# Random-feature attention: where the squared norms of a token group are made among the projections

**Trace summary.** The page is one execution under the profiler, slowest core; times in us unless marked ns, Lnnn a source line. Parts: engine busy times, 40 slices in busy tenths (PEclk is TensorE's granted clock), DMA queues, the critical chain, the costliest instruction groups (busy, mean ns, idle before and its releaser), DMA issues. The chain is left out here.

```text
span 3072.8 us, 45299 instructions
## 1 busy us (share of the span) xinstructions
PE 2439.1 (79%) x16658; PEld 1686.4 (55%) x16658; DVE 1669.5 (54%) x2338; ACT 986.2 (32%) x1447; POOL 609.4 (20%) x344
## 2 busy tenths in 40 slices
PE   2989999768963199998048888897887599989799
PEld 2668888645853198987013334343333356667466
DVE  6236777343665011111238999999999454456311
ACT  3113444123430022222025455554553111134111
POOL 0000000000112500000704555555556100001000
PEclk7777888788985599999568988989898776679799
DMA  6001222224330455654202322222222011123000
GB/s 231 0 8 31 40 40 38 51 64 139 89 144 24 115 172 168 173 171 119 73 18 70 89 83 89 86 87 83 83 90 96 27 47 57 52 72 90 7 16 21
DMA packets 218400, 242.38 MB, mean 79 GB/s; under 512 B 64226, under 2 KB 160994, under 8 KB 216291
## 3 DMA queue, kind: packets, MB, share of 16 engines
q1 hardware_dynamic: 212164, 228.59, 25.1%
q0 software_dynamic: 6144, 12.59, 1.4%
HBM read 177.49 MB, written 54.00 MB: 75 GB/s over the span
## 5 line engine op out<-in xcount | busy, mean ns | idle before, releaser
L1671 POOL TENSOR_TENSOR s_hs<-s_hs,s_Cs 128x1536 f32<-128x1536 f32 x128 | 439.6, 3435 | 411.6 <-DVE s_banks L1731 411.6
L1941 PE MATMUL s_banks<-s_hs,ident 128*128 128x512 f32 x768 | 407.3, 674 | 84.0 <-POOL s_hs L1671 63.8
L1737 DVE TENSOR_TENSOR_SCAN s_hs<-s_dA,s_banks 128x1536 f32<-128x1536 f32 x128 | 429.3, 3354 | 34.1 <-ACT s_dA L1844 20.0
L1941 PEld LDWEIGHTS s_banks<-s_hs,ident 128*128 128x128 f32 x768 | 159.2, 215 | 313.4 <-issue 214.1
L859 POOL TENSOR_TENSOR h<-h,x 128x192 f32<-128x192 f32 x64 | 37.6, 588 | 1321.1 <-DVE x L978 877.1
L1512 PE MATMUL e_H<-e_sT,e_w 96*128 96x256 f32 x936 | 236.6, 382 | 5.2 <-DMA e_b<-in_eb 5.2
L1455 ACT ACTIVATE e_hT<-e_H,e_w 128x256 f32<-128x256 f32 x234 | 111.0, 474 | 382.6 <-PE e_H L1512 382.6
L1404 DVE TENSOR_SCALAR e_sT<-e_T,cols 96x256 f32<-96x256 f32 x78 | 38.6, 535 | 324.9 <-PE e_T L1491 324.9
L1505 PE MATMUL e_O<-e_w,e_hT 128*128 128x192 f32 x936 | 192.0, 330 | 0.0
L1512 PEld LDWEIGHTS e_H<-e_sT,e_w 96*128 96x128 f32 x936 | 173.6, 191 | 21.0 <-DMA e_b<-in_eb 5.7
L1505 PEld LDWEIGHTS e_O<-e_w,e_hT 128*128 128x128 f32 x936 | 157.6, 190 | 18.4 <-ACT e_hT L1455 8.1
(11 more groups left out here) (357 smaller groups left out, 4251.2 us busy)
## 6 DMA issues: line engine op xcount, KB each, us to landing
s_Bs<-scan_rows SPq DMA_DIRECT2D x128, 256.0 KB, 3.6
s_Cs<-scan_rows SPq DMA_DIRECT2D x128, 256.0 KB, 3.3
e_w<-in_e SPq DMA_DIRECT2D x39, 579.0 KB, 5.4
e_w<-in_e SPq DMA_DIRECT2D x39, 576.0 KB, 4.8
xin<-in_patches SPq DMA_DIRECT2D x8, 1536.0 KB, 8.5
query_key_rows<-a_qkT SPq DMA_DIRECT2D x8, 1152.0 KB, 7.0
a_qk<-query_key_rows SPq DMA_DIRECT2D x32, 288.0 KB, 3.3
query_key_rows<-m_qkT SPq DMA_DIRECT2D x8, 1152.0 KB, 6.2
```

The costliest lines, as they stand in the source:

```text
L1671: nc.gpsimd.tensor_tensor(by_chunk(hs[:, r]), by_chunk(hs[:, r]), Cs[:, k].broadcast_to([P, IC, GT]), ALU.mult).then_inc(s_hc, 1)
L1737: nc.vector.tensor_tensor_scan(hs[:, s % HR], dA[:, p], U, 0.0, ALU.mult, ALU.add).then_inc(s_scan, 1)
L1941: mm = nc.tensor.matmul(Y[:, i, :], c.ident[:, :], hs[:, s % HR, i * GT:(i + 1) * GT], start=(s == 0), stop=(s % STATES == STATES - 1))
```

**Timings so far.**

| what | value |
|---|---|
| median of three runs | 3095.36 us (3073.83 to 3111.4) |
| profiled execution | 3074.47 us, span 3072.8 us |
| granted clock over the span | 0.825 of full |
| TensorE matmul busy | 2439.1 us, 79% |
| VectorE busy | 1669.5 us, 54% |
| ScalarE busy | 986.2 us, 32% |
| GpSimd busy | 609.4 us, 20% |

**Computes.**

```python
q, k, v = (split_heads(x @ W + b) for W, b in ((Wq, bq), (Wk, bk), (Wv, bv)))   # 12 heads of 16

def _softmax_kernel(data, proj):            # proj: 128 x 16
    data = data / sqrt(sqrt(16))
    data_dash = einsum('blhd,md->blhm', data, proj)
    diag_data = sum(square(data), axis=-1, keepdims=True) / 2     # the squared norms
    stab = max(data_dash, axis=-1, keepdims=True)
    return ratio * (exp(data_dash - diag_data - stab) + EPS)

q_prime, k_prime = _softmax_kernel(q, proj), _softmax_kernel(k, proj)
kvs = einsum('blhm,blhd->bhmd', k_prime, v)
attention = einsum('blhm,bhmd->blhd', q_prime, kvs) / den[..., None]
```

**Change tried.** A group's 16 norm matmuls are no longer made behind its own values. They are cut into four parts of four, and part `i` of the group before is made behind part `i` of the projections of the present group; the last group's norms follow at the end. The transposes of the next group move from behind the fourth part to behind the second. TensorE waits at the start of a group for the copies of the values of the group before (`s_va`), and ahead of the values for the copies of the norms (`s_normsd`). ScalarE waits for a part's norms before it writes the squares of that part anew.

```diff
@@ VectorE
                     nc.vector.tensor_scalar(qk_all[:, i, bass.ds(g * GT, GT)], Q[0:DC, i, :], 1.0, None,
                                             ALU.mult).then_inc(s_qs, 1)
+                if inner(g) or g > 0:
+                    norms(g - 1)
                 for a in range(2):
                     dve.wait_ge(s_v, g * 2 + a + 1)
...
+            def norms(g):
+                dve.wait_ge(s_norms, g * 4 + 4)
+                for a in range(2):
                     nc.vector.tensor_scalar(diag[:, bass.ds(g * TPG + 2 * a, 2), :, :].rearrange("p j k h -> p (j k h)"),
-                                            diag_ps(a), 1.0, None, ALU.mult).then_inc(s_va, 1)
+                                            diag_ps(a), 1.0, None, ALU.mult).then_inc(s_normsd, 1)
@@ ScalarE
             def group(g, b, last=False):
-                if inner(g) or g > 0:
-                    act.wait_ge(s_v, g * 2)
                 for i in range(4):
+                    if inner(g) or g > 0:
+                        act.wait_ge(s_norms, (g - 1) * 4 + i + 1)
                     act.wait_ge(s_qs, g * 4 + i + 1)
                     nc.scalar.activation(sq[:, i, :], Q[0:DC, i, :], ACT.Square).then_inc(s_sq, 1)
-                    if i == 2 and not last:
+                    if i == 1 and not last:
                         turned(g + 1, 1 - b)
@@ TensorE
+            def norms(i):
+                for a in range(2):
+                    for jj in range(2):
+                        j = 2 * a + jj
+                        at = (jj * 2 + i // 2) * HEADS
+                        o = diag_ps(a)[:, at:at + HEADS].rearrange("p (b c r) -> p b c r", b=3, c=2)[:, :, i % 2, :]
+                        mm = nc.tensor.matmul(o, sq[:, i, j * P:(j + 1) * P], blk, start=True, stop=True)
+                mm.then_inc(s_norms, 1)
+
             def group(g, b, last=False):
                 pe.wait_ge(s_xT, g * 2 + 2)
                 if inner(g) or g > 0:
                     pe.wait_ge(s_sq, g * 4)
+                    pe.wait_ge(s_va, g * 2)
                 for i in range(4):
                     w = (wq if i < 2 else wk)[:, :, (i % 2) * DC:(i % 2 + 1) * DC]
                     nc.tensor.matmul(Q[0:DC, i, :], w[:, 0, :], xT[:, b, 0, :], start=True, stop=False)
                     nc.tensor.matmul(Q[0:DC, i, :], w[0:DC, 1, :], xT[0:DC, b, 1, :], start=False, stop=True).then_inc(s_q, 1)
-                if not last:
-                    turn(g + 1, 1 - b)
+                    if inner(g) or g > 0:
+                        norms(i)
+                    if i == 1 and not last:
+                        turn(g + 1, 1 - b)
                 if inner(g) or g > 0:
-                    pe.wait_ge(s_va, g * 4)
+                    pe.wait_ge(s_normsd, g * 2)
...
-                pe.wait_ge(s_sq, g * 4 + 4)
-                for a in range(2):
-                    for jj in range(2):
-                        j = 2 * a + jj
-                        for kind in range(2):
-                            for cc in range(2):
...
-                                mm = nc.tensor.matmul(o, sq[:, 2 * kind + cc, j * P:(j + 1) * P], blk, start=True, stop=True)
                     mm.then_inc(s_v, 1)
```

More of the change, by code:

```diff
@@ L361, in performer @@
         s_n, s_T, s_xT, s_q, s_qs, s_sq, s_v, s_va, s_ready = [sem(x) for x in ("n", "T", "xT", "q", "qs", "sq", "v", "va", "ready")]
+        s_norms, s_normsd = sem("norms"), sem("normsd")
         s_lq, s_lv = [sem("lq0"), sem("lq1")], [sem("lv0"), sem("lv1")]
@@ L382, in inner, with groups @@
             return not isinstance(t, int)
+        def groups(eng, group):
+            group(0, 0)
+            group(1, 1)
+            with eng.Fori(1, GROUPS // 2 - 1) as i:
+                for b in range(2):
+                    group(i * 2 + b, b)
+            group(GROUPS - 2, 0)
+            group(GROUPS - 1, 1, last=True)
         @block.sync
@@ L450, in group @@
                         V[:, a, 0:2 * D].rearrange("p (j h d) -> p j h d", j=2, d=DH), 1.0, None, ALU.mult).then_inc(s_va, 1)
+            def norms(g):
+                dve.wait_ge(s_norms, g * 4 + 4)
+                for a in range(2):
                     nc.vector.tensor_scalar(diag[:, bass.ds(g * TPG + 2 * a, 2), :, :].rearrange("p j k h -> p (j k h)"),
-                                            diag_ps(a), 1.0, None, ALU.mult).then_inc(s_va, 1)
+                                            diag_ps(a), 1.0, None, ALU.mult).then_inc(s_normsd, 1)
             rows(0, 0)
[L455 to L460, removed]
+            groups(dve, group)
+            norms(GROUPS - 1)
+            dve.wait_ge(s_va, GROUPS * 2)
+            dve.wait_ge(s_normsd, GROUPS * 2)
             dve.wait_ge(s_qs, GROUPS * 4)
@@ L507, in group @@
             def group(g, b, last=False):
-                if inner(g) or g > 0:
-                    act.wait_ge(s_v, g * 2)
                 for i in range(4):
+                    if inner(g) or g > 0:
+                        act.wait_ge(s_norms, (g - 1) * 4 + i + 1)
                     act.wait_ge(s_qs, g * 4 + i + 1)
                     nc.scalar.activation(sq[:, i, :], Q[0:DC, i, :], ACT.Square).then_inc(s_sq, 1)
-                    if i == 2 and not last:
+                    if i == 1 and not last:
                         turned(g + 1, 1 - b)
             turned(0, 0)
[L517 to L521, removed]
+            groups(act, group)
             def step(t, p):
@@ L573, in group @@
                         nc.tensor.matmul(o, xT[:, b, 0, j * P:(j + 1) * P], wv[:, 0, :], start=True, stop=False)
-                        nc.tensor.matmul(o, xT[0:DC, b, 1, j * P:(j + 1) * P], wv[0:DC, 1, :], start=False, stop=True)
-                pe.wait_ge(s_sq, g * 4 + 4)
-                for a in range(2):
-                    for jj in range(2):
-                        j = 2 * a + jj
-                        for kind in range(2):
-                            for cc in range(2):
-                                at = (jj * 2 + kind) * HEADS
-                                o = diag_ps(a)[:, at:at + HEADS].rearrange("p (b c r) -> p b c r", b=3, c=2)[:, :, cc, :]
-                                mm = nc.tensor.matmul(o, sq[:, 2 * kind + cc, j * P:(j + 1) * P], blk, start=True, stop=True)
+                        mm = nc.tensor.matmul(o, xT[0:DC, b, 1, j * P:(j + 1) * P], wv[0:DC, 1, :], start=False, stop=True)
                     mm.then_inc(s_v, 1)
             turn(0, 0)
[L587 to L591, removed]
+            groups(pe, group)
+            pe.wait_ge(s_sq, GROUPS * 4)
+            pe.wait_ge(s_va, GROUPS * 2)
+            for i in range(4):
+                norms(i)
             pe.wait_ge(s_ready, 2)
```

**Effect.** Change in run time: -0.63%.

The changed kernel takes 3072.12 us, the median of 18 runs (3057.32 to 3086.1), the kernel before 3088.74 us over 18 runs taken beside them. The ratio is 0.9937, with a 95% interval of 0.9915 to 0.9958: faster by 0.4 to 0.9%, 13 to 26 us. The forecast was 3089 us, 6 us under the 3095.36 us that three runs of the kernel before had given. The unaltered changed kernel, measured again with the experiments, gave 0.9959 (0.9933 to 0.9985). Over all fast runs, 30 of the changed kernel and 47 of the one before (a 48th, 3114.72 us at a lower granted clock, was slow), the means are 3073.5 us and 3088.7 us, 15.1 us apart, with a standard error of 2.2 us.

The account below looks back on a forecast made before the run. TensorE, gapless in the projection stage, sets its end. Clock minus 3.2 us and waits plus 2.1 give 1.1 us less a group, 8 us over seven, minus about 1 for the tail: 7 of 3095; forecast 3089 us, range 3070 to 3114.

Parts of the forecast that it names:

- the clock holds: Projection stage: with norm matmuls in fours behind 512-column projection pairs, the clock stays up in most groups, minus 3.2 us a group.
- what the low clock costs: Projection stage: about 3.0 us a group lost on the next group's projections, with the slower norms about 3.2 us.
- the two new waits: TensorE's path in each group: waits for the copies of V and of the norms, together plus 2.1 us.
- the wait at a group's start: TensorE, start of a group: waits for the last copy of V; hand-over 0.31, copy 0.56, 0.2 back, about 1.1 us.
- the one ahead of the values: TensorE, ahead of V: waits for the norms' two copies, about 0.9 us; the Q copy may stretch it to 1.1.
- The 0.2 us that the prediction allowed for the way back to TensorE: Part of each of the two waits: 0.2 us from the end of the copies back to TensorE.
- a seventh group: Projection stage: the saving of 1.1 us a group was counted over seven groups, 8 us.
- the tail: End of the projection stage: it now waits once more, taking about 1 us off the gain.
- within 1%: Whole kernel: the changed time stays within 1% of the time before, chance 0.94.
- The rival told in the prediction: Projection stage: the clock falls all the same or more often; waits cost 15 us, low level 5 more: 3115 us; no separate chance.

**Why the prediction was right about the mechanism and too small in its size.**

**Main cause.** The kernel got faster because TensorE's clock no longer falls once a group in the projection stage. Before, 16 six-column matmuls stood in one run in each group, and the clock sat at 1.2 GHz for 6.8 us, from within that run on into the next group's projections; with the same matmuls in four short runs between 512-column projections the granted clock over 103 us is 1.00 instead of 0.80. A group went from 17.46 to 15.52 us and the stage from 142.3 to 129.4 us. With the 16 matmuls put together again inside the new order, the clock fell once a group again and the stage took 141.4 us. The Trainium skill, on its page TensorE: Matmul & The Clock Gate, in the section Why this matters for your kernels, warns of idle gaps between matmul bursts. The trace of the kernel before goes further: by its records TensorE's matmuls fill 18.00 of 18.00 us, and the clock still falls.

**Right: the clock holds.** The prediction expected it to stay up in most groups; once it had risen in the first group it stayed up in all, until the last group's own norms, which still stand in one run of 16, where it fell at 203.87 us. It read the mechanism from three facts of the trace before: the level fell at 110.94 us, during the norms; it came back during the projections (117.73 us in the prediction; the window of 117.50 to 118.00 us at 0.73 gives 117.77); one projection took 2.00 us in between and 1.02 us after.

**Too small: what the low clock costs.** The prediction counted 3.2 us a group: half of the 5.9 us that fell on the projections, and 0.2 us for the norms. But the norms too ran at half speed for 0.85 us, so one fall of 6.8 us costs 3.4 us. And the falls start 17.07 us apart, the groups 17.46 us, so a group can hold more than one fall: in the six groups from 94.29 to 199.05 us the clock was low for 43.3 us in all (windows of half a microsecond; the mean of the whole stretch is 0.79). That is 7.2 us a group, and half of it, 3.6 us, is lost.

**Nearly nothing: the cutting of the run itself.** At full clock the single run of norms takes 3.49 us from its start to the next projection (111.84 to 115.33 us, with the norms put together again in the new order). Cut in four, each part lengthens the way from one projection pair to the next from 1.72 to 2.57 us, together 3.4 us. So the matmuls themselves are cheaper by 0.1 us a group at most; what the short runs save is the clock.

**Too large: the two new waits.** It counted 1.1 us for the wait at a group's start and 0.9 to 1.1 us for the one ahead of the values, 2.1 us in all. The first costs 1.03 us: with that wait moved behind the first projections a group took 14.49 us instead of 15.52. The second costs 0.71 us: from the start of the last norms to the values it is 1.52 us in the group read (118.66 to 120.18; 1.36 to 1.52 in the six groups), from other norms to the next projection 0.81 us. Together 1.74 us. The error lies mainly in the second: the copies of the norms started 0.15 us after the recorded end of the norms (119.61 to 119.76 us), not 0.31, took 0.36 us as a pair, not twice 0.20, and the values followed 0.06 us behind them. The 0.2 us that the prediction allowed for the way back to TensorE came from no row.

**The sum, and the step that failed.** The terms give -3.6 - 0.1 + 1.03 + 0.71 = -1.96 us a group, where 1.94 was measured and 1.1 forecast. The step that failed is the sizing of these two terms: the low clock's cost, put at 3.2 us a group and measured at 3.6, and the two waits, put at 2.1 us and measured at 1.74. Each error is small beside its term, but both go the same way, and the forecast was the difference of the two; over six groups they make 5 of the 6 us that were missing. The rest is at the ends of the stage, where the prediction took a seventh group at 1.1 us less 1 us for the tail, next to nothing; measured were 3.45 us gained at the first group, which makes no norms of its own now (0.7 us of it chance, for the low clock at its start ended earlier), and 2.2 us lost at the end. So the stage gave 12.9 us, not 7.

**The whole.** The measured 15.1 us between the means, with a standard error of 2.2, agree with the stage's 12.9 us. The measured time lay in the forecast's range, and the change stayed within 1% as forecast, but both say little: the range was drawn from the scatter of three runs, and the forecast gain of 6 us was less than half of the measured one. The rival told in the prediction, a clock that falls all the same, did not come about: 3115 us were given for it, and even the experiment that put the norms together again and brought the fall back took 3086 us.

**Open.** What decides whether a fall lasts 3.4 or 6.8 us was not found: with the same code both came about from group to group. Nor is it known how much longer a run of norms could be before the clock falls, since only runs of 4 and 16 matmuls were tried. The stage was traced twice with the change and once before it.

**What to carry to other kernels.**

A busy engine is not a fast one: look at the granted clock beside the busy time, in windows short enough to see it fall, and price a low stretch at half its length for everything that runs in it. Tiny matmuls in short runs between wide ones can keep the clock up where one long run loses it, and that pays if the waits that the new order brings cost less than the clock gives back; here 1.7 us of waits a group stood against 3.6 us. One of the two waits was not needed where it stood: taken only ahead of the norms, behind the first projections, it held nothing up, and the stage was 7.4 us shorter again. When a forecast is the difference of two such terms, take each by its start-to-start times, the ends of the stage too, before the range is drawn.

**What the hardware showed that was not expected.**

The clock fell with no gap in TensorE's matmul records in the kernel before, and not always during the run of six-column matmuls: with all norms behind the first projection part it fell at 116.95 us, 1.6 us after the 512-column matmuls had begun again. Low stretches of 3.4 and of 6.8 us both came about with the same code. And the feature stage, unaltered, took between 328 and 357 us in six traces, at a granted clock between 0.50 and 1.00 in windows of 20 us; the 0.50 stood from 300 to 320 us in a trace of the changed kernel, with TensorE's matmuls filling all 20.00 us. That spread of the stage, 28 us, is more than twice what the change gained.
